# A Perceiver layer in one kernel: key bank, prologue order and unused matmuls changed

## What was changed

Keys of steps 4 and 6 (`other_key_bank`: even n from LEAD up to LEAD + LAG - 2) are accumulated in bank 6 instead of bank 0, and in the first steps the projections of keys wait for the low part of one step earlier. The 12 `fill` matmuls of each first step, which used bank 6, are gone. In the prologue the order on three engines changes: the values of step 0 come ahead of the keys of step 1, the first two maxima come ahead of the values of step 2, the low part of the value weights comes ahead of the first `keys_low`, and ScalarE does the context and the value weights before the first `keys_high`. Unused matmuls are added in the causal attention (6 become 16; 6, three times 3, 4 and 4 are new) and 17 between the experts' third product and the first turn.

```diff
+def other_key_bank(n):
+    return n % 2 == 0 and LEAD <= n < LEAD + LAG - 1
...
+        def key_bank(n):
+            return B[6] if other_key_bank(n) else B[0]
...
             context_high(0)
             act.wait_ge(S["ld_const"], 16)
             act.activation(ident_r[:, :], ident, ACT.Copy).then_inc(S["act_ident"], 1)
-            keys_high(0)
             context_high(1)
             act.wait_ge(S["ld_v"], 16)
             act.activation(wv[:, 0, :, :], w["xv"][:, :, :], ACT.Copy).then_inc(S["act_wkvh"], 1)
+            keys_high(0)
             first_keys_half()
+            values_out(0)
+            context_high(2)
             keys_high(1)
...
-            values_out(0)
-            context_high(2)
             values_out(1)
...
                 if not swapped and i == 0:
-                    pe.wait_ge(S["kl_ready"], n)
+                    pe.wait_ge(S["kl_ready"], n - 1 if LEAD < n < LEAD + LAG else n)
...
-                    if i == 0 and m == 0:
+                    if i == 0 and m == 0 and n:
                         pe.wait_ge(S["cl_ready"], n + LEAD + 1)
...
-            def keep_busy(n):
+            def keep_busy(n, bank=B[6]):
 
                 for _ in range(n):
-                    pe.matmul(B[6][:, 0:P], ident, ident, start=True, stop=True)
+                    pe.matmul(bank[:, 0:P], ident, ident, start=True, stop=True)
...
             project(xnT, ["xq"], B[5]).then_inc(S["pe_q"], 1)
+            pe.wait_ge(S["dve_wkvl"], 2)
+            for j in range(2):
+                for half in range(2):
+                    values(0, j, half)
...
-            pe.wait_ge(S["dve_wkvl"], 2)
-            for n in range(2):
-                for j in range(2):
-                    for half in range(2):
-                        values(n, j, half)
+            for j in range(2):
+                for half in range(2):
+                    values(1, j, half)
...
             pe.wait_ge(S["act_q0"], 1)
+            early_maxima(0, 0)
+            early_maxima(0, 1)
             for j in range(2):
                 for half in range(2):
                     values(2, j, half)
             for t in range(LAST + 2):
                 n = t - LAG
                 if t < LAG:
-                    early_maxima(t, 0)
-                    early_maxima(t, 1)
+                    if t:
+                        early_maxima(t, 0)
+                        early_maxima(t, 1)
+                    else:
+                        pe.wait_ge(S["cl_ready"], LEAD + 1)
...
-                    fill(12)
                     project_both(t + LEAD, False, 0, 5)
...
             project(xnT, ["fv"], B[2]).then_inc(S["pe_c_proj"], 1)
-            keep_busy(6)
+            keep_busy(16)
...
+            keep_busy(6, B[3])
             for g in range(GROUPS):
                 pe.wait_ge(S["act_c_exp"], g + 1)
...
                 last.then_inc(S["pe_c_pT"], 1)
+                keep_busy(3 if g < GROUPS - 1 else 4, B[3] if g < GROUPS - 1 else B[6])
...
             last.then_inc(S["pe_c_pv"], 1)
+            keep_busy(4)
             pe.wait_ge(S["dve_c_oT"], 1)
...
             up(0, 1, 0)
+            keep_busy(17)
             turn(0, 0)
...
             turned(xnT, B[4], "pe_xnT", "dve_xnT")
+            dve.wait_ge(S["act_wkvh"], 2)
+            dve.tensor_tensor(wv[:, 1, :, :], w["xv"][:, :, :], wv[:, 0, :, :].bitcast(F32), ALU.subtract
+                              ).then_inc(S["dve_wkvl"], 1)
             keys_low(0)
...
-            dve.wait_ge(S["act_wkvh"], 2)
-            dve.tensor_tensor(wv[:, 1, :, :], w["xv"][:, :, :], wv[:, 0, :, :].bitcast(F32), ALU.subtract
-                              ).then_inc(S["dve_wkvl"], 1)
```

More of the change, by code:

```diff
@@ L406, in keys_high @@
                 for t in range(2):
-                    last = act.activation(kst[n % 2][:, 0, t * SK:(t + 1) * SK], k_bank[:, t * SK:(t + 1) * SK],
+                    last = act.activation(kst[n % 2][:, 0, t * SK:(t + 1) * SK], key_bank(n)[:, t * SK:(t + 1) * SK],
                                           ACT.Identity, bias=kbias[:, t:t + 1])
@@ L623, in keys_product @@
                     keys_placed(n - LEAD + 1)
-                last = pe.matmul(k_bank[:, cols], wk[rows, pw, c, t * P:(t + 1) * P], cparts[n % 2][rows, pc, c, :],
+                last = pe.matmul(key_bank(n)[:, cols], wk[rows, pw, c, t * P:(t + 1) * P], cparts[n % 2][rows, pc, c, :],
                                  start=not swapped and i == 0, stop=swapped and i % 6 == 5, skip_group_check=True)
@@ L709, in maxima_both @@
                 max_product(n, 2 * m + 1, 1)
-            def fill(n):
-                for _ in range(n):
-                    pe.matmul(sc_bank[2][:, 0:SK], ident_r[top, :], qM[top, 0:2, :], start=True, stop=True)
             def turn_max(b):
@@ L1122, in keys_low @@
                     cols = slice(t * SK, (t + 1) * SK)
-                    last = dve.scalar_tensor_tensor(kst[n % 2][:, 1, cols], k_bank[:, cols], kbias[:, t:t + 1],
+                    last = dve.scalar_tensor_tensor(kst[n % 2][:, 1, cols], key_bank(n)[:, cols], kbias[:, t:t + 1],
                                                     kst[n % 2][:, 0, cols].bitcast(F32), ALU.add, ALU.subtract)
```

## The computation

```python
x = x + cross_attention(layernorm(x), ctx, Wq, bq, Wk, bk, Wv, bv, Wo, bo)   # 16 heads of 16, 12544 keys
x = x + linear_attention(layernorm(x), ...)                                 # gated, feature map
y = layernorm(x)
h = y + causal_attention(rmsnorm(y, attn_norm_w), wq, wk, wv, wo, freqs)    # 16 heads, rotary, 128 rows
x = x + h + moe_ffn(rmsnorm(h, ffn_norm_w), router, w1, w2, w3)             # 8 experts, top 2
```

## Baseline

| What | Before |
|---|---|
| Median of 3 runs (lowest to highest) | 535.7 us (535.12 to 536.69) |
| Profiled execution: its own time, its span | 535.16 us, 533.4 us |
| Busy in the span: TensorE, VectorE, ScalarE, GpSimd | 504.4, 386.6, 346.4, 90.0 us |
| Mean granted TensorE clock | 0.984 |
| Stretches with the clock at 0.50 or partly so | 459 to 463, 469 to 480, 493 to 497 us |
| Share of the chain that ended last: TensorE, VectorE, ScalarE | 86%, 9%, 2% |

### Profiler output for the unedited kernel

The page is one execution under the profiler, slowest core; times in us unless marked ns, Lnnn a source line. Parts: engine busy times, 40 slices in busy tenths (PEclk is TensorE's granted clock), DMA queues, the critical chain, the costliest instruction groups (busy, mean ns, idle before and its releaser), DMA issues.

```text
span 533.4 us, 19592 instructions
## 1 busy us (share of the span) xinstructions
PE 504.4 (95%) x8408; PEld 459.6 (86%) x8408; DVE 386.6 (72%) x712; ACT 346.4 (65%) x688; POOL 90.0 (17%) x75
## 2 busy tenths in 40 slices
PE   7898999999999999999999999999989989775997
PEld 7888899999999999999999999999877878564886
DVE  5488877777877777787787877787774347938574
ACT  3422687787778878878788787877766720162663
POOL 6761101111111110110110111110000000052000
PEclk9999999999999999999999999999999999869899
DMA  6554544343344434434434344432380079900000
GB/s 200 163 170 150 162 146 140 121 141 125 123 156 148 133 126 138 148 117 160 132 127 144 119 150 137 147 107 91 132 279 4 3 250 377 320 1 1 2 0 10
DMA packets 44630, 70.65 MB, mean 132 GB/s; under 512 B 6784, under 2 KB 15104, under 8 KB 44416
## 3 DMA queue, kind: packets, MB, share of 16 engines
q1 hardware_dynamic: 44304, 69.02, 39.0%
q10 hardware_dynamic: 240, 0.39, 0.3%
HBM read 30.53 MB, written 0.13 MB: 57 GB/s over the span
## 4 chain that ended last, share of the span: by engine, by line
PE 86%; DVE 9%; ACT 2%; issue 1%; POOL 0%; DMA 0%; SPq 0%; DVEq 0%; ACTq 0%
PE weighted L763 17%; PE scores L746 15%; PE bank L642 13%; PE bank L624 13%; PE maxima L669 11%; PE scores L1043 3%; PE maxima L1027 2%; DVE stepmax L1140 2%; PE scores L771 2%; PE bank L1027 2%; PE scores L792 1%; PE bank L571 1%; DVE stepmax L1132 1%; PE bank L591 1%; PE scores L1036 1%
## 5 line engine op out<-in xcount | busy, mean ns | idle before, releaser
L1140 DVE TENSOR_REDUCE stepmax<-maxima 128x2 f32<-128x512 f32 x344 | 225.5, 688 | 73.6 <-PE maxima L669 68.8
L437 ACT ACTIVATE probs<-scores 128x512 f32<-128x512 f32 x376 | 204.1, 596 | 74.1 <-PE scores L746 73.5
L624 PE MATMUL bank<-cparts,wk 64*128 64x256 f32 x1104 | 176.7, 287 | 1.7 <-DVE kst L1123 1.7
L642 PE MATMUL bank<-wv,cparts 64*128 64x256 f32 x1104 | 171.0, 287 | 0.4
L624 PEld LDWEIGHTS bank<-cparts,wk 64*128 64x128 f32 x1104 | 145.5, 187 | 2.6 <-DVE kst L1123 2.6
L642 PEld LDWEIGHTS bank<-wv,cparts 64*128 64x128 f32 x1104 | 145.5, 186 | 1.5 <-PE bank L642 1.5
L746 PE MATMUL scores<-qmat,kT 64*128 64x128 f32 x1504 | 112.9, 265 | 1.3 <-DMA qmat<-maxT 0.6
L669 PE MATMUL maxima<-kT,qM 64*128 64x256 f32 x688 | 111.6, 305 | 1.5 <-DVE stepmax L1140 1.3
L351 POOL TENSOR_TENSOR cparts<-ctxT,cparts 128x512 fp32r<-128x512 f32 x49 | 62.9, 1283 | 285.2 <-ACT cparts L397 285.2
L746 PEld LDWEIGHTS scores<-qmat,kT 64*128 64x128 f32 x1504 | 103.4, 188 | 3.8 <-ACT probs L437 1.7
L763 PE MATMUL weighted<-probs,val 128*17 128x128 f32 x3136 | 96.5, 273 | 0.0
(11 more groups left out here) (224 smaller groups left out, 424.9 us busy)
## 6 DMA issues: line engine op xcount, KB each, us to landing
kT<-kst SPq DMA_DIRECT2D x291, 128.0 KB, 2.6
ctxT<-in_ctxT SPq DMA_DIRECT2D x49, 256.0 KB, 3.2
w<-in_w SPq DMA_DIRECT2D x24, 512.0 KB, 10.1
bias<-in_biases SPq DMA_DIRECT2D x1, 1024.0 KB, 7.4
kT<-kst ACTq DMA_DIRECT2D x3, 128.0 KB, 3.2
qmat<-maxT SPq DMA_DIRECT2D x24, 8.0 KB
w_xk<-in_w_xk SPq DMA_DIRECT2D x1, 256.0 KB, 3.0
w_xq<-in_w_xq SPq DMA_DIRECT2D x1, 256.0 KB, 3.6
```

Source lines behind the costliest of these rows:

```text
L437: act.activation(probs[k % PROBS][:, :, :], late_bank[score_banks(k - q % 2)[q % 2]][:, :].rearrange("p (h q) -> p h q", q=P), ACT.Exp).th ...
L624: last = pe.matmul(k_bank[:, cols], wk[rows, pw, c, t * P:(t + 1) * P], cparts[n % 2][rows, pc, c, :], start=not swapped and i == 0, stop= ...
L642: last = pe.matmul(v_bank[:, cols], cparts[n % 2][rows, pc, c, j * P:(j + 1) * P], wv[rows, pw, c, :], start=not swapped and i == 0, stop= ...
L1140: dve.tensor_reduce(heads[:, 2 * m:2 * m + 2], bank[:, :].rearrange("p (i k) -> p i k", i=2), AX_X, ALU.max).then_inc(S["mx_read"], 1)
```

## Expected

VectorE's chain bounds the first steps, TensorE the 49 following, half clock slows the late stages. First steps 2, prologue 2.5 and late stages 5 sum to 9.5 us: 535.7 to 526.2 us, range 523 to 530.

## On the chip

The kernel now needs 1.5% less time.

The kernel after takes 527.27 us (median of 4, 526.36 to 528.59) against 536.12 us of the kernel before (median of 4, 535.12 to 536.69): a ratio of 0.9849, 95% interval 0.9827 to 0.9871, so 1.5% or 8.9 us less.

What follows compares the result with a forecast made beforehand.

Steps and rivals of the forecast that it cites:

- The late term: Causal attention and experts: added matmuls fill gaps and lift half clock, 5 us counted of a possible 7.5.
- the two early terms: First steps, 2 us from two key banks, and prologue, 2.5 us from its new order.
- The first steps: First steps: with two banks projections no longer wait for the keys' low part; five steps give 2.5 us, 2 counted.
- VectorE's own work becomes the limit: First steps: four maxima of 1.23 us and about 0.85 us for the low part make some 5.8 us a step.
- banks are handed back in turn: First steps: the reason to count only 2 us of the 2.5 us from five steps.
- The unused matmuls of the first steps: First steps: the fill matmuls lay in the wait and give nothing themselves.
- The prologue: Prologue: context starts earlier and values go behind the maxima, but the first keys' copy is delayed; 2.5 us gained.
- The way to slower: Late chain stays at half clock despite added matmuls (4 us), late first keys undo first steps: about 538 us; slower 0.02.

Runs made afterwards that it cites:

- the last one measured: Kernel after with value weights and step 1's context loaded first, VectorE's second maximum ahead of keys' low part, causal attention's unused matmuls adjusted: 523.88 us, ratio 0.9800.

## Review

### Why the prediction was right

The forecast was 526.2 us, with a range of 523 to 530 us; measured were 527.27 us against 536.12 us before, so 8.9 us less where 9.5 were forecast. The main cause is TensorE's granted clock in the late, serial stages, which was at 0.50 for some 17 us before and is at 1.00 there in all profiles of the kernel after. With the unused matmuls of the causal attention and the experts added alone, the kernel took 531.09 us instead of 535.08, 4.0 us less, and its profile at a clock of 1.00 is 5.5 us shorter than the profile of before. The rest is an earlier start of the main steps, 3.8 us in an execution whose clock stayed at 1.00, of which a part is lost again wherever the clock falls. The late term came out by the mechanism that was forecast. That the two early terms came out near their size was in part luck, since their mechanisms were not the ones forecast.

**The late stages: 5 us predicted, 4.0 us in the median and 5.2 us at full clock.** The prediction said that some 15 us of work at half clock would shrink by 5 of the possible 7.5 us, because VectorE's and ScalarE's pieces do not shrink and some unused matmuls end late. Between the landmarks of an execution of after at full clock, 3.5 us go from the causal attention up to the experts' first turn and 1.7 us from the experts. That the second part needs its own unused matmuls is shown too: without those 17 the first turn again came after 3.88 us without matmuls, the clock fell to 0.50 for some 3 us, and none of six executions kept a clock of 1.00.

**The first steps: 2 us predicted, 2.0 us found, for another reason.** The prediction said that with two key banks TensorE stalls for the copy of the values instead of the keys' low part, that VectorE's own work becomes the limit, at 5.8 us a step, and that five steps then give 0.5 us each. The stall came (0.85 us ahead of the projections of steps 1 and 2), but the limit was another. Steps of 5.88 us did come, but that the two figures agree is chance. VectorE still idled for 0.5 us in such a step, and its own work is 5.36 us: the prediction added up durations of 1.23 us, while the wide maxima start 1.13 to 1.14 us apart, since one begins before the record of the last ends. What set the step was that TensorE waits for the bank of the second wide maximum, which VectorE reads only after the keys' low part, and that 13 pairs of projections stand behind that wait in TensorE's program order. With the second maximum put ahead of the low part, the same VectorE work made steps of 5.36 us, in two of the steps; in the next two the chain of waits ran through the DMA that places the keys (4.08 us), ScalarE's copies and TensorE, and nothing was gained. The step of the prediction that failed is "VectorE's own work becomes the limit"; "banks are handed back in turn" was put down as a small loss and was the limit itself. Nor did the five steps give 0.4 or 0.5 us each: step 0 lost 0.4 us, steps 1 to 3 gained 1.1 us together, and step 4 gained 1.2 us, most of it for the reason told next.

**The unused matmuls of the first steps.** The prediction said that they "lay in the wait and give nothing themselves". In two of the five steps that was wrong, in opposite directions. In step 4 the 12 stood on the chain of waits, most of them in a piece of 1.39 us, and the step fell from 7.12 us to 5.90 in the whole change. With the second bank alone it took 5.91 us, and with 8 of them put back beside it 6.48, so by an estimate from these two (0.07 us each) the 12 cost 0.9 us of the 1.2. In step 0 they kept the clock up: with the second bank alone and without them, TensorE idled for 1.9 us, ran at half clock behind it, and step 0 took 7.71 us instead of 6.31; the kernel took 536.23 us against 535.08 us of the kernel before beside it, although its later steps were shorter. With unused matmuls put back, step 0 took 6.31 us at a clock of 1.00, and the whole kernel 535.14 us against 535.87. In time the two cannot be told apart for certain (ratios of 1.0026 and 0.9994, their intervals overlap). In the whole change step 0 did not fall to half clock where the values of step 2, 1.7 us of matmuls, now stand in just that gap; the sum came out right with both effects unseen.

**The prologue: 2.5 us predicted, 1.8 us found in one execution.** The wait of 1.70 us for the context went, but one of 2.2 us for the split of the value weights came, which the prediction had named as a delay of the first keys' copy and not as a wait of TensorE. The size is uncertain: in six profiles with this order of the prologue and the clock at 1.00 up to there, the first wide maximum starts between 20.4 and 21.5 us, against 22.3 to 22.6 us in four profiles with the old order, so the gain is 0.8 to 2.3 us. Loading the value weights first cut the wait to 0.66 us and brought the first maximum to 20.0 us, which is what the term lacked. That an earlier start stays is shown: from the first to the last weighted values the main steps take 366.8 us after and 366.9 before.

**The way to slower.** It had some 40 added matmuls at 0.2 us each at half clock. The change adds 50, and a row of the kernel before has three of them (six records) in 1.49 us at half clock, some 0.5 us each; 0.2 us is their price at full clock (16 in 3.73 us with the late matmuls alone). On its own terms, with half of them on the path, this rival would so have cost some 12 us instead of 4 (an estimate from that row); it did not come about, since the clock rose.

**The remaining 1 us.** At full clock the kernel after takes 525.9 to 526.8 us, around the forecast. The median is higher where executions with a stretch at half clock are among the measured ones, 7 of 15 in all. What sets off such a stretch in one execution and not in the next stays open: with 8 unused matmuls in the prologue's wait three of five executions were below full clock, with 8 in each of first steps 1 to 4 one of five, and neither settles it.

### What to carry to other kernels

Before counting unused matmuls as free to keep or to remove, look at each place where they stand: at the granted clock behind the wait that they fill (12 of them kept step 0 at full clock), and at the chain of waits, on which the same 12 cost about 0.9 us in step 4. When a buffer is doubled, ask which hand-back ends last next, and in what order the reading engine does its work; and follow the chain through all steps, since the swap of two VectorE operations gave 0.5 us in two steps and nothing in the two behind, 0.9 us in all against 1.8 us of the second bank with unused matmuls put back. Do not add up the durations of single operations to get an engine's own limit; take the distance from start to start (1.13 us here where each lasts 1.23). Look for waits without matmuls in serial stages (the shortest that half clock followed here was 1.3 us), judge such a change by executions at equal granted clock, and try the parts together, since here three parts (late matmuls, second key bank, order of the prologue) that made 0.64% alone made 1.5% together.

### What the runs showed of the hardware

**The clock and idle time.** In the profiles the granted clock fell to 0.50 (1.2 GHz) behind waits without matmuls of 1.9 us in a first step, 2.5 us and 3.88 us in the late stages, and behind waits of 1.3 and 2.1 us in some executions only. The Trainium skill says, on its page "TensorE: Matmul & The Clock Gate", section "What's actually happening", that half clock is the default and activity releases it; the late stages agree, since unused matmuls alone took the clock from 0.50 to 1.00 there.

**Half clock with a busy TensorE.** In two profiles, of the kernel after with 8 unused matmuls more in the prologue and of the kernel after without the 17 in the experts, the clock was at 0.50 in the middle of the main steps, from 388 to nearly 402 us and from 381 to 395 us, where TensorE was busy for all of nearly every window. The matmuls were slower there too, not only the record of the clock: those of the weighted values took up to 421 ns, against at most 285 ns in the kernel after at full clock. The first of the two set the last weighted values back by 3.6 us. Just ahead of them TensorE was idle for 0.15 to 0.45 us, much less than in the waits above, and the execution of the kernel after at full clock has idle time like it in the same place (1.71 of 2 us busy from 386 to 388 us) without a fall. The rule that activity releases the clock does not explain a fall while the engine is busy; the cause is open.

**VectorE beside GpSimd.** The split of the value weights takes 0.69 us on VectorE while GpSimd clears memory, as in the kernel before, but more beside a GpSimd subtraction. The timeline of the profiled execution of the kernel after:

```profile
11.16 1.27 POOL L358 TENSOR_TENSOR cparts<-ctxT,cparts 128x512 fp32r<-128x512 f32 x1 [1.52 <-ACT cparts L404]
11.81 1.17 DVE L1188 TENSOR_TENSOR wv<-w_xv,wv 128x512 fp32r<-128x512 f32 x1 [4.63 <-ACT wv L466]
```

It ends 0.55 us after GpSimd's (11.16 + 1.27 = 12.43 and 12.98 us), and TensorE waits for it. With the value weights loaded first it took 1.34 us, again beside that subtraction, and again ended 0.54 us after it. In another kernel with the value weights loaded first, the last one measured, the split started 0.34 us ahead of the subtraction: it took 0.69 us, and the subtraction 1.49 instead of 1.27 us. The Trainium skill says, on its page "SBUF — State Buffer", section "SBUF: two separate sides", that a VectorE operation with two SBUF inputs and a GpSimd operation that reads SBUF lock each other out of one pair of ports; the order of starts and the durations agree with it.
